# One attention and mixture-of-experts layer: the hand-over between attention and experts, and the last tile's router and shared-expert work, in another order

**Profile.** One profiled execution on the slowest core, in us unless ns is written; L12 is line 12 of the kernel. 1 busy time (PEld: TensorE's weight loads), 2 busy tenths in 40 slices (PEclk: granted clock), 3 DMA queues, 4 the chain that ended last, 5 costly groups with the idle time before them and its releaser, 6 DMA issues.

```text
span 1627.2 us, 45245 instructions
## 1 busy us (share of the span) xinstructions
PE 1500.0 (92%) x16430; PEld 1089.0 (67%) x16431; DVE 1290.8 (79%) x3107; ACT 1030.5 (63%) x2344; POOL 989.1 (61%) x1596
## 2 busy tenths in 40 slices
PE   9878999999889999998899999988999999889990
PEld 3355777777667777776667777766677777667870
DVE  2587888888878889888788888888787888766676
ACT  1366666666667666666566666665766666557770
POOL 3257774536288754656888777677886755264440
PEclk6799999999999999999999999999999999999995
DMA  6255753321363333203643322135543210347518
GB/s 189 37 120 134 165 83 63 65 58 35 63 123 70 75 65 70 58 17 72 110 92 70 70 61 54 29 73 95 104 67 63 58 34 16 103 123 242 162 56 314
DMA packets 331031, 144.69 MB, mean 89 GB/s; under 512 B 278498, under 2 KB 321541, under 8 KB 330824
## 3 DMA queue, kind: packets, MB, share of 16 engines
q1 hardware_dynamic: 305744, 105.67, 32.3%
q10 hardware_dynamic: 18168, 19.41, 4.0%
q0 software_dynamic: 6912, 16.83, 3.1%
HBM read 47.04 MB, written 29.53 MB: 47 GB/s over the span
## 4 chain that ended last, share of the span: by engine, by line
PE 64%; DVE 16%; ACT 5%; DMA 4%; issue 4%; SPq 1%; POOL 1%; ACTq 0%; DVEq 0%; POOLq 0%
PE of_ps L698 26%; PE s_ps L698 23%; PE t_ps L872 13%; DVE pT L1668 5%; DMA qT<-work 2%; DVE smax L1639 2%; DVE smax L1621 2%; ACT pT L1065 1%; ACT probs L1199 1%; PE of_ps L980 1%; PE t_ps L966 1%; ACT work L1065 1%; DVE weights L1878 1%; DVE o_sb L1502 1%; DVE smax L1643 1%
## 5 line engine op out<-in xcount | busy, mean ns | idle before, releaser
L1668 DVE TENSOR_TENSOR pT<-t_ps,pT 128x512 f16<-128x512 f32 (+3 forms) x688 | 409.7, 598 | 121.3 <-ACT pT L1065 118.4
L1065 ACT CAST pT<-t_ps 128x512 f16<-128x512 f32 (+3 forms) x688 | 354.6, 515 | 230.2 <-PE t_ps L872 229.0
L698 PE MATMUL s_ps<-kT,qT 128*128 128x512 f16 (+3 forms) x2112 | 474.9, 337 | 4.4 <-DMA qT<-work 3.7
L872 PE MATMUL t_ps<-id,probs 128*128 128x128 f32 x2304 | 381.0, 280 | 27.1 <-DVE pT L1668 15.9
L872 PEld LDWEIGHTS t_ps<-id,probs 128*128 128x128 f32 x2304 | 256.7, 142 | 123.1 <-issue 73.7
L1194 ACT ACTIVATE probs<-s_ps,nmax,fac 128x640 f32<-128x640 f32 (+3 forms) x256 | 269.1, 1051 | 0.2
L698 PEld LDWEIGHTS of_ps<-ckv,pT 128*128 128x128 f16 x6912 | 241.0, 98 | 41.8 <-DVE o_sb L1502 10.1
L698 PE MATMUL of_ps<-ckv,pT 128*128 128x64 f16 x6912 | 257.8, 193 | 7.7 <-DVE o_sb L1502 7.4
L698 PEld LDWEIGHTS s_ps<-kT,qT 128*128 128x128 f16 x2112 | 203.7, 98 | 71.6 <-DMA qT<-work 4.4
L698 PE MATMUL of_ps<-weights,xT 128*128 128x512 f16 (+1 forms) x936 | 197.9, 348 | 17.6 <-ACT work L1065 5.5
L1948 POOL TENSOR_TENSOR os_<-o_sb,os_ 128x512 f16<-128x512 f32 x60 | 70.1, 1169 | 153.3 <-ACT os_ L1065 151.4
(11 more groups left out here) (238 smaller groups left out, 2476.8 us busy)
## 6 DMA issues: line engine op xcount, KB each, us to landing
wgu_sb<-wgu ACTq DMA_DIRECT2D x8, 704.0 KB, 4.7
work<-lists SPq DMA_DIRECT2D x40, 128.5 KB, 2.3
qT<-lists SPq DMA_DIRECT2D x40, 128.5 KB, 2.8
x_sb<-x SPq DMA_DIRECT2D x32, 128.0 KB, 2.5
x<-x SPq DMA_DIRECT2D x32, 128.0 KB, 2.5
dense<-den SPq DMA_DIRECT2D x32, 128.0 KB
weights<-dense ACTq DMA_DIRECT2D x1, 4096.0 KB, 21.4
qT<-y_exp SPq DMA_DIRECT2D x16, 256.0 KB, 6.8
```

Of the source, the lines that this page charges most:

```text
L698: return pe_.matmul(o, a, b, start=start, stop=stop)
L872: last = pe_.transpose(t_ps[:, h, c * P:(c + 1) * P], probs[:, u % 2, g * L + j * P:g * L + (j + 1) * P], id32[:, :])
L1065: return act.copy(o, i)
L1668: dve.tensor_tensor(pT[:, u % 2, 1, h, 0:w], t_ps[:, h, 0:w], pT[:, u % 2, 0, h, 0:w], ALU.subtract).then_inc(s.lo_p, 1)
```

**Starting point.**

| what | value |
|---|---|
| time, median of 3 runs | 1617.57 us (1613.17 to 1618.74) |
| the profiled execution's own time | 1630.28 us |
| span of its profile | 1627.2 us |
| PE busy | 1500.0 us (92%) |
| DVE busy | 1290.8 us (79%) |
| ACT busy | 1030.5 us (63%) |
| POOL busy | 989.1 us (61%) |
| PE's share of the chain that ended last | 64% |
| DVE's share of that chain | 16% |

**Reference program.**

```python
kv = (c_kv @ Wkvb).reshape(b, s, H, NOPE_DIM + V_DIM)
...
scores = jnp.where(causal[None, None], einsum('bhqd,bhkd->bhqk', q_full, k_full) * scale, min)
probs = softmax(scores);  attn = einsum('bhqk,bhkd->bhqd', probs, v);  x = x + attn @ Wo
...
def ffn(x):                                   # x: layernormed, [4096, 256]
    topk_w, topk_idx = jax.lax.top_k(softmax(x @ gate_w.T), 2)          # 16 experts
    h = swiglu(einsum('th,ehj->etj', x, w_gate_up))                     # inner width 176
    y = einsum('eti,eih,te->th', h, w_down, combine)
    return y + swiglu(x @ shared_gate_up) @ shared_down                 # shared inner width 352
x = x + ffn(layernorm(x))
```

**Patch.**

1. PE: the values product of the last attention unit and the gate product of tile NT - 2 change places. The wait for the split expert weights, the read of the expert numbers and then the values follow the gate product; the input transposes of expert tile 0 stand between the two halves of the values.
2. ACT: `out_hi` of the last half tile (the high part of the attention output) comes after the first expert's gate function, not ahead of the two input copies.
3. DVE: `gate_hidden` of NT - 2 comes ahead of `out_norm`; `router` comes after `up_hidden`; `taken_blocks` moves from ahead of the expert tiles to expert tile 6.
4. The down product of the last token tile moves on PE from expert tile 14 to 15, and with it on DVE `places` (14 to 15), `later_blocks` (15 to 16), `later_table` (17 to 18), `store_table` (18 to 19), and on PE `turn_table` (18 to 19).
5. POOL: `picks` and `hidden_lo` of the last token tile come after the stores (`send`) of expert tiles 0 to 7, not 0 to 10.

```diff
--- before.py
+++ after.py
@@ -873,7 +873,7 @@
                                          probs[:, u % 2, g * L + j * P:g * L + (j + 1) * P], id32[:, :])
                 last.then_inc(s.p_made, 1)
 
-            def values(t, u):
+            def values(t, u, between=None):
 
                 i, g_ = t % TB, unit_of(t, u)
                 G, U = GROUP[i], units(t)
@@ -883,6 +883,8 @@
 
                     pe_.wait_ge(s.o_ready, 2 * t + u // (U // 2))
                 for h in range(2):
+                    if h == 1 and between is not None:
+                        between()
                     pe_.wait_ge(s.lo_p, 2 * g_ + h + 1)
                     for c, (g, j) in enumerate(half_tiles(i, h)):
                         head = (u * G + g) % (H // 2)
@@ -953,8 +955,6 @@
             pe_.wait_ge(s.wo_copied, H // 4)
             for t in range(NT):
                 section(t)
-            values(NT - 1, units(NT - 1) - 1)
-
 
             pe_.wait_ge(s.tab_ready, 1)
             gates(NT - 2)
@@ -1005,7 +1005,8 @@
 
             pe_.wait_ge(s.split, E * SPLIT_STEPS)
             read_experts(0, 0)
-            xg_transposes(0, 0, 0, 0)
+
+            values(NT - 1, units(NT - 1) - 1, lambda: xg_transposes(0, 0, 0, 0))
             xg_transposes(1, 1, 1, 0)
             expert_up(0, 0, expert(0))
             ups(NT - 2)
@@ -1032,9 +1033,9 @@
                     gates(NT - 1)
                 if n == 11:
                     ups(NT - 1)
-                if n == 14:
+                if n == 15:
                     down(NT - 1)
-                if n == 18:
+                if n == 19:
                     turn_table(2, ("down", NT - 1))
 
             nc.disable_value_cache = False
@@ -1298,10 +1299,10 @@
                 y_copy(n, q, m)
 
             gate_act(NT - 2)
-            out_hi(NT - 1, 1)
             xg_copy(0, 0)
             xg_copy(1, 1)
             expert_gate(0, 0)
+            out_hi(NT - 1, 1)
             expert_hi(0, 0)
             hidden_hi(NT - 2)
             xg_copy(2, 0)
@@ -1812,11 +1813,10 @@
                 dve.wait_ge(s.m_hT, n + 1)
                 dve.tensor_copy(m_hT_sb[:, :, :, :].rearrange("p a k n -> p (a k n)"), ot[0:KE, 0:4 * P]).then_inc(s.m_hTs, 1)
 
+            gate_hidden(NT - 2)
             out_norm(NT - 1, 1)
-            gate_hidden(NT - 2)
+            up_hidden(NT - 2)
             router(NT - 2)
-            taken_blocks()
-            up_hidden(NT - 2)
             def tile(n, par):
 
                 last = isinstance(n, int)
@@ -1841,18 +1841,20 @@
                 if n == 4:
                     dve.memset(pad[:, 0:2 * D], 0.0)
                     dve.memset(pad[:, 2 * D:ROW].bitcast(I32), 2 * NY).then_inc(s.used_ready, 1)
+                if n == 6:
+                    taken_blocks()
                 if n == 10:
                     gate_hidden(NT - 1)
                     router(NT - 1)
                 if n == 11:
                     up_hidden(NT - 1)
-                if n == 14:
+                if n == 15:
                     places(NT - 1)
-                if n == 15:
+                if n == 16:
                     later_blocks()
-                if n == 17:
+                if n == 18:
                     later_table()
-                if n == 18:
+                if n == 19:
                     store_table(2, EARLY, FULL)
                 if n == 22:
                     link(dve.tensor_tensor(w_d[:, :, :], lg_all[:, :, :], top_all[:, :, 0:1].broadcast_to([P, NT, E]), ALU.subtract))
@@ -2040,11 +2042,11 @@
             norm(pool, NT + 4, NT - 1)
             expert_rows(NT - 1)
             scatter(NT - 2)
-            for n in range(5, 11):
+            for n in range(5, 8):
                 send(n, n)
             picks(NT - 1)
             hidden_lo(NT - 1)
-            for n in range(11, 15):
+            for n in range(8, 15):
                 send(n, n)
             scatter(NT - 1)
             for n in range(15, EARLY):
```

**Predicted.** TensorE was taken to bound the expert tiles to their end. Wait 3.6 plus slowdown 1.5 gave 5.1 us, less 0.4 for VectorE, hand-over 0: 4.7 us, from 1617.6 to 1612.9 us, range 1609 to 1617.5.

**Effect.** Run time stayed within half a per cent, down by 0.4%.

| what | before | after |
|---|---|---|
| time, median of 5 runs | 1616.76 us (1613.17 to 1618.74) | 1609.85 us (1608.59 to 1611.69) |
| ratio of the times | | 0.996, 95% interval 0.9941 to 0.998 |
| span of the profiled execution | 1627.2 us | 1607.2 us |
| table copy (`tab<-of_ps`) to the end of the span | 229.98 us | 224.52 us |
| table copy to the last expert tile's down product on PE | 188.92 us | 183.34 us |

What follows compares the result with a forecast made beforehand.

Steps and rivals of the forecast that it cites:

- The wait: At the last token tile's down product: three stores fewer ahead bring the low part 3.9 us forward, removing TensorE's 3.56 us wait.
- One expert tile on: Last token tile's down product one expert tile later: a further round, some 2 us without the hole and the down product.
- The clock behind the hole: Slowdown after TensorE's wait goes too: 0.9 us for the gate/up product, 0.6 for the down product and transposes, 1.5 together.
- The pile-up on VectorE: After the down product VectorE has places and later blocks in two rounds without slack from the hole: 0.4 us taken back.
- The hand-over: Attention to experts: gates ahead of the values free a few tenths on ScalarE, the router costs about as much; counted 0.
- The strongest way to the other side: Later router and output normalisation delay first expert rounds 2 us, VectorE pile-up takes 3.5 more: 1618.0 us; no separate chance given.
- even chances: Whole kernel: faster by over 0.3% 0.47, within 0.3% 0.48, slower 0.05.

**Why the prediction was right.**

**The main cause.** Before the change TensorE stood still for 3.56 us ahead of the last token tile's shared down product and then worked at a lower clock, because GpSimd made the low part of the hidden values only behind six stores of expert results. With the picks (the marks of each token's two experts, which GpSimd makes just ahead) and the low part three stores sooner and nothing else changed, the stretch from VectorE's copy of the table of expert tiles, just ahead of the experts, to their last down product fell from 188.92 to 183.55 us, 5.37 of the 5.58 us that the whole change takes off it, and the time to 0.9953 of before (0.9926 to 0.9979).

**The wait.** The prediction said that three stores of about 1.29 us each would bring the low part 3.9 us forward, and that the wait would go altogether. The low part came 4.14 us sooner with the whole change and 4.03 us with the earlier picks alone, and the wait is gone in both. The low part is what is left when the high part, written by ScalarE, is taken off. ScalarE wrote the high part like this, before and after:

```profile
1441.49 0.48 ACT L1065 CAST hs<-hid 128x352 f16<-128x352 f32 x1 [1.00 <-DVE hid L1554]
```

```profile
1426.83 0.48 ACT L1066 CAST hs<-hid 128x352 f16<-128x352 f32 x1 [1.00 <-DVE hid L1555]
```

The Trainium skill says in "PSUM — Partial Sum Buffer", section "Engine vs sequencer instructions", that the queues of ScalarE, VectorE and GpSimdE are strict FIFO. The trace before agrees: the high part of these values was written by 1441.97 us, and the low part started only at 1446.07, behind stores and the picks. So there were 4.1 us to be had here. The change takes them all: the high part is now ready at 1427.31 us and the low part starts at 1427.39. By these rows a fourth store out of the way would have brought it no further forward, since it would have had to wait for ScalarE; no run tried that. The prediction had not looked at this limit; that its 3.9 us fit inside these 4.1 us was luck.

**One expert tile on.** The prediction counted the down product's later place as about 2 us of further room. Alone, it left 1.53 us of the 3.56 us wait, 2.03 less, and won 3.67 us up to the last down product. Beside the earlier picks it is not needed for the gain: 5.37 us without it, 5.49 with it. So the two parts do not add up; either one takes much of the same hole. Beside the earlier picks it is room: the transpose of the hidden values is issued 3.55 us ahead of the down product without it and 5.55 us with it (1428.27 to 1433.82), and in the three traces with a wait it took 3.26 to 3.30 us from its issue to the start of the down product.

**The clock behind the hole.** This is the term that was sized too small: 1.5 us, of which 0.9 for the gate/up product behind the hole and 0.6 for the down product and the transposes beside it. The granted clock in the trace before was this, first in the 3.2 us with no matmul, then in the 3.8 us after it, then in the next 4 us (columns: window, length, busy time of PE, PE weight load, DVE, ACT and POOL, granted clock, DMA share, GB/s):

```profile
1447.00:1450.20 3.20, 0.00 (x0) 0.00 (x0) 0.00 (x0) 0.66 (x2) 2.51 (x3) 1.00 0.52 131
1450.20:1454.00 3.80, 3.75 (x23) 2.73 (x24) 1.56 (x10) 0.09 (x1) 1.65 (x3) 0.61 0.62 186
1454.00:1458.00 4.00, 4.00 (x39) 3.15 (x37) 3.24 (x10) 2.49 (x6) 3.11 (x3) 0.95 0.65 170
```

The hidden transposes of expert tile 16 started 57.68 us after the table copy before, and 52.23 us after it with the earlier picks alone, 5.45 us sooner. Less the 3.56 us of waiting and 0.07 that were there by tile 14, 1.8 us are the slow stretch, most of it at 1.2 GHz, the lower of the two levels. The rows give the same: the gate/up product took 1.97 us in place of 1.06, the down product 1.43 in place of 1.15, the two groups of transposes 0.63 in place of 0.39 each, and the expert's down product behind them 0.98 in place of 0.82, in sum 1.8 us. So the 0.9 was right and the 0.6 should have been 0.9. The Trainium skill names the two levels in "TensorE: Matmul & The Clock Gate", section "What's actually happening": 1.2 GHz in the idle state, 2.4 GHz in the busy one. The trace agrees: the same six matmuls took 1.97 us behind the hole and 1.06 without it. With the wait cut to 1.53 us by the later down product alone, the granted clock stayed at 1.00.

**The pile-up on VectorE.** The prediction took back 0.4 us for placing the tokens and recounting the blocks in two rounds that no longer had slack from the hole. This step failed: the hole had given no slack. In the trace before, VectorE stood idle through it and did this work only behind it, and TensorE then waited 1.22 us for VectorE:

```profile
1452.15 0.42 DVE L1813 COPY work<-of_ps 88x512 f16<-88x512 f16 x1 [5.23 <-PE of_ps L980]
...
1459.79 1.00 PE L698 MATMUL s_ps<-wd_sb,work 88*128 x6 [1.22 <-DVE work L1813]
```

In the trace after, the same wait is there one tile on, and is shorter:

```profile
1441.75 0.94 PE L698 MATMUL s_ps<-wd_sb,work 88*128 x6 [0.81 <-DVE work L1814]
```

From tile 16 to tile 20 the kernel before took 10.24 us, and with the later down product and the earlier picks it took 10.29. It cost 0.05 us, not 0.4; the pile-up of before was already there and only moved one tile on.

**The hand-over.** The new order at the hand-over (gate product ahead of the values, output copy, router and block count later) was counted at 0, and alone it moved the last down product from 188.92 to 188.98 us. The first gate/up product came 0.35 us sooner, and the router, 0.45 us between the shared up product and the first expert product, took this back. By tile 14 some 0.15 us are left of it in the whole change. The strongest way to the other side, first rounds 2 us later and a pile-up that takes 3.5 us more, did not come at all.

**The sum.** Up to the last down product the traces show 5.6 us where 4.7 were forecast: 0.3 from the clock, 0.4 from the pile-up that did not come, and 0.1 to 0.2 from the hand-over. The errors have one sign, so none hid another. The time fell by 6.9 us between the medians, to 1609.85 us, inside the range of 1609 to 1617.5. That says less than the terms do, as the range, set from the earlier median of 1617.6 us, reached from 8.6 us of gain to 0.1. Whether the gain is over 0.3%, which the forecast had left at even chances, is not settled: the interval of the ratio (0.9941 to 0.998) is 0.2 to 0.59%, or 3.2 to 9.5 us. It holds the 5.6. What the remaining 1.3 us are stays open. The single changes show such a rest too. Against the median of 31 runs of the kernel before, the time fell by 0.3 to 2.3 us more than the trace of the experts does, and by 1.3 us even with the hand-over alone, whose trace shows no gain. A part lies outside the spans: device time less span is 2.5 us in the median of those 31 runs and 1.9 us in the 5 of the changed kernel. The rest may be spread, as the times of before range from 1609.19 to 1632.41 us.

**What to carry to other kernels.**

Where TensorE waits for a chain over another engine and a transfer, look at what that engine does in order ahead of its link, and move work that nobody waits for behind it: here two changed loop bounds gave 5.4 us. Ask also what that link waits for next: here the high part from ScalarE, which is now ready only 0.08 us before it is used. Shortening a wait can be worth more than its own length: cut from 3.56 to 1.53 us, it brought 3.7 us, since the clock stayed up behind it. And take the difference of two traces from a landmark just ahead of the change, since two profiled executions of the same code can lie 14 us apart before it is reached.

**What the runs showed that I had not expected.**

- A wait of 3.56 us on TensorE was followed by a granted clock of 0.61 over the next 3.8 us, and cost 1.8 us besides itself; one of 3.62 us, with the hand-over changed alone, was followed by 0.57 over the next 4 us. A wait of 1.53 us was followed by 1.00, and the product behind it took no longer than elsewhere.
- The place where the low clock fell differed between two kernels with the same hole. Before, the down product took 1.43 us and the gate/up product 1.97; with the hand-over changed alone they took 1.92 and 1.81. Both had lost the same by the end (188.92 and 188.98 us to the last down product).
- In the first 60 us the granted clock was 0.60 in one profiled execution and 0.91 to 0.94 in the five others, and the first projection came at 58.0 us as against 43.26 to 43.74.
